# A selective-scan stage: drives turned one block earlier, a sampled check, and part of the step sizes finished inside the scan loop

### Which function is being tuned?

```python
dt = jnp.clip(jax.nn.softplus(jnp.einsum('blo,eo->ble', dt_raw, W_dt) + b_dt), 0.0001, 10.0)
A = -jnp.exp(jnp.minimum(A_log, 5.0))
def step(h, inp):
    dt_t, B_t, C_t, u_t = inp
    dA = jnp.exp(jnp.clip(dt_t[:, :, None] * A, -20.0, 0.0))
    dB_u = jnp.clip(dt_t[:, :, None] * B_t[:, None, :] * u_t[:, :, None], -10.0, 10.0)
    h = jnp.clip(h * dA + dB_u, -100.0, 100.0)
    y = jnp.einsum('bdn,bn->bd', h, C_t)
    return (h, y)
...
yn = (y - mu) * jax.lax.rsqrt(var + LN_EPS) * ln_g + ln_b
y = yn + D_param * u
y = y * jax.nn.silu(z)
return jnp.einsum('ble,de->bld', y, W_out)
```

### Which lines change?

In the loop, `turn_drive` is called one block earlier, ahead of each turn of h; before, it was called ahead of the turns of blocks 1 to 3 and once behind the last. The check is kept for states 0 to 3 of each sequence; for the others the decays' and steps' limits are tested instead, with the least step taken from the ends of the raw steps (`read_ends`) and some small operations behind the loop. The first two drives are made by GpSimd in the input stage. There, the exponentials of sequence 1 and its logarithm, and the exponential of sequence 2, are issued inside the loop over the sequences; the last two operations of sequence 2's steps move into states 2 to 5 of the scan loop (`keep_part`). VectorE takes two of the four copies of y out of PSUM at a sequence's end, and the product for the next sequence is turned at state 11 instead of 13.

The diff, cut to its core:

```diff
@@ -3320,6 +3322,8 @@
                 pe.wait_ge(pre_ready, b - 1)
+                if not exact:
+                    pe.wait_ge(ends_read, b - 1)
             nc.tensor.matmul(b_ps[:, b % 2, :], c["ones"][NX - 1:NX, :], xd[NX - 1:NX, :], start=True, stop=True).then_inc(dt_ps_ready, 1)
...
@@ -3374,12 +3378,17 @@
-        def add_parts(b):
-            dve.wait_ge(soft_ready, b + 1)
+        def add_parts(b, n):
+            dve.wait_ge(soft_ready, n + 1)
             to = dt[:, b].rearrange("p c t -> p (c t)")
             V.scalar_tensor_tensor(out=to, in0=to, scalar=0.0, in1=soft[:, b % 3].rearrange("p c t -> p (c t)"), op0=ALU.max, op1=ALU.add).then_inc(dt_ready, 1)
-            dve.wait_ge(dt_ready, b + 1)
+            dve.wait_ge(dt_ready, n + 1)
             V.tensor_scalar(to, to, 1e-4, 10.0, ALU.max, ALU.min).then_inc(dt_kept, 1)
+
+        def read_ends(b):
+            dve.wait_ge(pre_ready, b + 1)
+            V.tensor_reduce(T["ends"][:, 0, b:b + 1], b_ps[:, b % 2, :], AX, ALU.max)
+            V.tensor_reduce(T["ends"][:, 1, b:b + 1], b_ps[:, b % 2, :], AX, ALU.min).then_inc(ends_read, 1)
...
@@ -3401,18 +3410,27 @@
                 split(0)
+            else:
+                read_ends(0)
             convolve(2)
...
                 split(1)
-            add_parts(0)
+            else:
+                read_ends(1)
+            add_parts(0, 0)
             convolve(3)
...
             else:
+                read_ends(2)
                 first_product()
-            for b in range(1, BATCH):
-                add_parts(b)
+            add_parts(1, 1)
+            if not exact:
+                read_ends(3)
+            add_parts(3, 2)
+            if exact:
+                add_parts(2, 3)
         program()
...
@@ -3480,21 +3498,40 @@
                 take_rows(b)
-                if last:
-                    exponentials((1, 2), 4)
-                else:
+                if not last:
                     channels(b + 1, 2)
...
                     gates(b + 1)
-                if b == 0:
-                    exponentials((0,), 1)
-                    logarithms((0,), 2)
-            exponentials((3,), 7)
+                if b < 2:
+                    exponentials((b,), 2 * b + 1)
+                    logarithms((b,), 2 * b + 2)
+                elif not last:
+                    exponentials((b,), 2 * b + 1)
             if not exact:
                 take_first()
-            logarithms((1, 2, 3), 8)
+            exponentials((3,), 7)
+            logarithms((3, 2), 8)
+        program()
+
+    @block.gpsimd
+    def _(pool):
+        def program():
+            if exact:
+                return
+            drives = T["aw"][:, 3:5]
+            pool.wait_ge(z_stored, 16 * BATCH)
+            pool.wait_ge(u_ready, BATCH * C4)
+            pool.wait_ge(ct_copied, 1)
+            for i in range(2):
+                for tb in range(QT):
+                    pool.wait_ge(turned_copied, tb + 1)
+                    ins = nc.gpsimd.tensor_scalar(drives[:, i, tb], T["dtu"][:, tb], T["bc"][:, 0, tb, i:i + 1],
+                                                  1.0, ALU.mult, ALU.mult)
+                ins.then_inc(first_drives, 1)
+                pool.wait_ge(first_drives, i + 1)
+                nc.gpsimd.tensor_scalar(drives[:, i], drives[:, i], 10.0, -10.0, ALU.min, ALU.max)
         program()
...
@@ -3642,14 +3679,17 @@
     u_all, dt_all, dtu, h_all, bc = (T[n] for n in ("u", "dt", "dtu", "h", "bc"))
-    dA, wT, loose = T["aw"][:, 0:2], T["aw"][:, 2:4], T["aw"][:, 4]
-    STRIDE = 6
+    dA, wT, loose = T["aw"][:, 0:2], T["aw"][:, 3:5], T["aw"][:, 2]
+    part_added, part_kept = G.sem("part_added"), G.sem("part_kept")
+    MADE = 2
+    STRIDE, SAMPLED = 6, 4
+    CHECKS = BATCH * SAMPLED
     turned_dtu = (dtu[:], xn[:, 0:8, :].rearrange("p a b -> p (a b)").rearrange("p (n t) -> p n t", t=DI))
...
         "w_made", "clipped", "w_turned", "dA_ready", "h_ready", "t_ready", "t_read", "acc_done", "y_copied", "product", "checked"))
-    Y_AT, DTU_AT = 1, 13
+    Y_AT, DTU_AT = 1, 11
     uses = []
...
@@ -3732,8 +3772,8 @@
                 pe.wait_ge(h_ready, g - 1)
-            if k == 0:
-                pe.wait_ge(clipped, i + 1)
+            if k == 0 and i >= MADE:
+                pe.wait_ge(clipped, i - MADE + 1)
             for tb in range(QT):
...
@@ -3745,11 +3785,9 @@
                 gather(r - 1)
-            if kind == "h" and tb and C4 * (i + 1) + tb < C4 * N:
-                turn_drive(C4 * (i + 1) + tb)
+            if kind == "h" and C4 * (i + 1) + tb + 1 < C4 * N:
+                turn_drive(C4 * (i + 1) + tb + 1)
             turn(r)
-            if kind == "h" and tb == QT - 1 and C4 * (i + 2) < C4 * N:
-                turn_drive(C4 * (i + 2))
             if r >= 2 and not final:
...
@@ -3799,13 +3837,31 @@
         def check(i):
+            if i % NST >= SAMPLED:
+                return
             dve.wait_ge(h_ready, scanned(i, C4 - 1))
...
+        def copy_out(b):
+            dve.wait_ge(acc_done, QT * NST * (b + 1))
+            if b + 1 < BATCH:
+                dve.wait_ge(t_ready, use_of["dtu", b + 1, QT - 1] + 1)
+            for k in range(C4 // 2):
+                V.tensor_copy(loose[:, k], acc[:, k, :]).then_inc(y_copied, 1)
+
+        def keep_part(k):
+            V.scalar_tensor_tensor(out=dt_all[:, 2, k], in0=dt_all[:, 2, k], scalar=0.0, in1=loose[:, k], op0=ALU.max, op1=ALU.add).then_inc(part_added, 1)
+            dve.wait_ge(part_added, k + 1)
+            V.tensor_scalar(dt_all[:, 2, k], dt_all[:, 2, k], 1e-4, 10.0, ALU.max, ALU.min).then_inc(part_kept, 1)
+
         def next_product(i):
             b, k = i // NST + 1, i % NST - 8
+            if 2 <= i < 2 + C4:
+                keep_part(i - 2)
             if b < BATCH and 0 <= k < C4:
+                if b == 2 and k == 0:
+                    dve.wait_ge(part_kept, C4)
                 if k == 0 and b >= 2:
...
@@ -3815,10 +3871,13 @@
             scan(i, 1)
+            if i % NST == 1 and i > NST:
+                copy_out(i // NST - 1)
             scan(i, 2)
...
         check(N - 1)
+        copy_out(BATCH - 1)
...
@@ -3882,7 +3941,19 @@
         ch.step(V.tensor_scalar(flag_f[:, 0:1], flag_f[:, 0:1], 1.99, 1e35, ALU.is_gt, ALU.mult))
-        ch.step(V.tensor_copy(hmax[:, BATCH * NST * 2:], flag_f[:, 0:1]))
+        ends, low = T["ends"], T["parts"][:, 9 * TILES:9 * TILES + C4 * 2].rearrange("p (n c) -> p n c", n=2)
+        least = T["parts"][:, 9 * TILES + 2 * C4:9 * TILES + 2 * C4 + 3]
+        ch.step(V.tensor_reduce(least[:, 0:1], ends[:, 0], AX, ALU.max))
+        ch.step(V.tensor_reduce(least[:, 1:2], ends[:, 1], AX, ALU.min))
+        for n in range(2):
+            ch.step(V.scalar_tensor_tensor(out=low[:, n], in0=cols[:, W_DT], scalar=least[:, n:n + 1], in1=cols[:, B_DT], op0=ALU.mult, op1=ALU.add))
+        ch.step(V.tensor_reduce(least[:, 2:3], low, mybir.AxisListType.XY, ALU.min))
+        ch.step(V.tensor_scalar(least[:, 2:3], least[:, 2:3], DT_RAW_MIN, 1e35, ALU.is_lt, ALU.mult))
+        ch.step(V.tensor_tensor(flag_f[:, 0:1], flag_f[:, 0:1], least[:, 2:3], ALU.add))
+        ch.step(V.tensor_reduce(least[:, 2:3], A[:, SAMPLED:], AX, ALU.max))
+        ch.step(V.tensor_scalar(least[:, 2:3], least[:, 2:3], -A_MIN, 1e35, ALU.is_gt, ALU.mult))
+        ch.step(V.tensor_tensor(flag_f[:, 0:1], flag_f[:, 0:1], least[:, 2:3], ALU.add))
+        ch.step(V.tensor_copy(hmax[:, BATCH * NST:], flag_f[:, 0:1]))
         statistics(0)
...
@@ -3903,7 +3974,7 @@
             ins.then_inc(w_made, 1)
-            pool.wait_ge(w_made, i + 1)
+            pool.wait_ge(w_made, i - MADE + 1)
             nc.gpsimd.tensor_scalar(wT[:, i % 2], wT[:, i % 2], 10.0, -10.0, ALU.min, ALU.max).then_inc(clipped, 1)
...
@@ -3917,6 +3988,8 @@
             b, n = divmod(i, NST)
+            if b == 2 and n == 0 and half == 0:
+                act.wait_ge(part_kept, C4)
             if i >= 2:
...
@@ -3940,7 +4013,7 @@
                 act.wait_ge(t_ready, use_of["dtu", b + 1, QT - 1] + 1)
-            for k in range(C4):
+            for k in range(C4 // 2, C4):
                 E.copy(loose[:, k], acc[:, k, :]).then_inc(y_copied, 1)
...
```

More of the change, by code:

```diff
@@ L3226, in selective_scan @@
         woutT = S.sb("woutT", [P, C4, DM])
-        hmax = S.sb("hmax", [P, BATCH * NST * 2 + 1])
+        hmax = S.sb("hmax", [P, BATCH * NST + 1])
+        ends = S.sb("ends", [P, 2, BATCH])
         flag_f, flag = S.sb("flag_f", [P, 2]), S.sb("flag", [P, 1], I32)
@@ L3236, in selective_scan @@
             h=[P, 2, C4, SEQ], rs=[P, SEQ]).items()}
-        T["aw"] = parts.aw
+        T["aw"], T["ends"] = parts.aw, ends
         T["dA"], T["w"] = T["aw"][:, 0:3], T["aw"][:, 3:5]
@@ L3294, in scan_inputs @@
          "pre_ready", "soft_step", "soft_ready", "dt_ready", "dt_kept", "ct_ready", "ct_copied"))
-    a_ready, first_made, turned, turned_copied = (G.sem(n) for n in ("a_ready", "first_made", "turned", "turned_copied"))
```

(13 more changed lines are left out.)

### What does the profiler show before the change?

One profiled execution on the slowest core, in us unless ns is written; L12 is line 12 of the kernel. 1 busy time (PEld: TensorE's weight loads), 2 busy tenths in 40 slices (PEclk: granted clock), 3 DMA queues, 4 the chain that ended last, 5 costly groups with the idle time before them and its releaser, 6 DMA issues. The chain is left out here.

```text
span 2523.6 us, 32844 instructions
## 1 busy us (share of the span) xinstructions
PE 2083.0 (83%) x12165; PEld 1471.6 (58%) x12165; DVE 1583.8 (63%) x3061; ACT 1070.8 (42%) x1713; POOL 654.9 (26%) x758
## 2 busy tenths in 40 slices
PE   6999898793699978969866799999789988482885
PEld 4666566582223325857732789889765643352574
DVE  5554454326677745731175889889766758758575
ACT  3443322111366653411037688878632236312340
POOL 2554221121322103012100778778102200000100
PEclk9998998797899997969988899999899989695896
DMA  4000202143854400034311000000301000000001
GB/s 121 2 2 4 101 1 100 56 166 98 125 71 62 44 8 16 1 114 160 115 50 50 1 1 1 1 1 1 113 27 38 1 1 0 0 9 22 1 1 40
DMA packets 88819, 108.91 MB, mean 43 GB/s; under 512 B 14367, under 2 KB 79788, under 8 KB 87629
## 3 DMA queue, kind: packets, MB, share of 16 engines
q1 hardware_dynamic: 81678, 96.28, 14.8%
q0 software_dynamic: 2880, 7.48, 0.8%
q10 hardware_dynamic: 4096, 2.97, 0.4%
HBM read 79.70 MB, written 27.00 MB: 42 GB/s over the span
## 5 line engine op out<-in xcount | busy, mean ns | idle before, releaser
L3798 DVE TENSOR_TENSOR_SCAN l2s_h<-l2w_aw,l2s_b_ps 128x512 f32<-128x512 f32 x256 | 303.7, 1211 | 38.6 <-PE l2s_b_ps L3738 31.1
L3931 ACT ACTIVATE g_xn<-l2s_c_ps,l2s_bc 128x512 f32<-128x512 f32 x256 | 174.6, 685 | 69.8 <-PE l2s_c_ps L3715 69.8
L591 DVE TENSOR_REDUCE l1at_nm<-l1at_s 128x1 f32<-128x512 f32 x256 | 162.0, 684 | 66.7 <-PE l1at_s L441 65.8
L3738 PE MATMUL l2s_b_ps<-g_ident,l2w_aw 128*128 128x128 f32 x1024 | 156.6, 276 | 35.0 <-POOL l2w_aw L3907 34.2
L691 ACT ACTIVATE g_xn<-l1at_s 128x512 f32<-128x512 f32 x256 | 143.5, 598 | 85.0 <-PE l1at_s L465 84.3
L3715 PE MATMUL l2s_c_ps<-g_ident,l2s_h 128*128 128x128 f32 x1024 | 156.0, 275 | 12.5 <-DVE l2s_h L3798 7.3
L3727 PE MATMUL l2s_big<-g_ident,g_xn 128*128 128x128 f32 x1024 | 153.6, 273 | 5.1 <-ACT l2w_aw L3944 5.1
L3922 ACT ACTIVATE l2w_aw<-l2s_dt,l2w_A 128x1024 f32<-128x1024 f32 x128 | 146.1, 1144 | 0.0
L3738 PEld LDWEIGHTS l2s_b_ps<-g_ident,l2w_aw 128*128 128x128 f32 x1024 | 121.1, 142 | 37.5 <-POOL l2w_aw L3907 29.5
L3904 POOL TENSOR_SCALAR l2w_aw<-l2s_dtu,l2s_bc 128x512 f32<-128x512 f32 x128 | 89.2, 714 | 168.1 <-POOLq L3248 135.3
L3715 PEld LDWEIGHTS l2s_c_ps<-g_ident,l2s_h 128*128 128x128 f32 x1024 | 116.9, 141 | 25.8 <-issue 11.6
(11 more groups left out here) (862 smaller groups left out, 4745.4 us busy)
## 6 DMA issues: line engine op xcount, KB each, us to landing
l1f_w<-in_L_ffn_w_dram SPq DMA_DIRECT2D x16, 1024.0 KB, 6.5
l0f_w<-L_ffn_experts_inter_dram SPq DMA_DIRECT2D x7, 1024.0 KB, 5.3
l0f_w<-n_L_ffn_experts_out_dram SPq DMA_DIRECT2D x7, 1024.0 KB, 10.3
l1at_qs<-l1at_parts SPq DMA_DIRECT2D x18, 256.0 KB, 9.6
l1at_ks<-l1at_parts SPq DMA_DIRECT2D x18, 256.0 KB, 20.9
expert_rows<-g_zeros SPq DMA_DIRECT2D x1, 4096.0 KB, 12.4
rows<-g_xn SPq DMA_DIRECT2D x8, 512.0 KB, 9.7
l0f_back<-expert_rows SPq DMA_DIRECT2D x8, 512.0 KB, 8.6
```

Source lines behind the costliest of these rows:

```text
L591: V.tensor_reduce(nm[:, s % 2, qts[0]:qts[-1] + 1, r], s1[:, u % 3, 0:len(qts) * KEYS].rearrange("p (q k) -> p q k", k=KEYS), AX, ALU.max, ...
L3738: ins = nc.tensor.transpose(w_ps[:, g % 2, tb * P:(tb + 1) * P], wT[:, i % 2, tb, k * P:(k + 1) * P], ident[:])
L3798: V.tensor_tensor_scan(out=h_all[:, i % 2, k, :], data0=dA[:, i % 2, k, :], data1=w_ps[:, (C4 * i + k) % 2, :], initial=0.0, op0=ALU.mult, ...
L3931: E.activation(hCT[:, tb, :], t_ps[:, r % 2, :], ACT.Copy, scale=bc[:, b, tb, NST + n:NST + n + 1]).then_inc(t_read, 1)
```

### How long did it take before?

| | |
|---|---|
| time, median of 3 runs | 2514.37 us (2513.71 to 2516.02) |
| profiled execution's own time | 2525.37 us |
| its span | 2523.6 us, granted TensorE clock 0.90 |
| busy over the span: TensorE, VectorE, ScalarE, GpSimd | 2083.0, 1583.8, 1070.8, 654.9 us |
| first scan begins / last check begins | 1401.3 / 1782.1 us |

### Did it help?

New time over old: 0.987, so faster.

The changed kernel took 2480.24 us (median of 4 runs, 2476.87 to 2484.12) against 2515.19 us before (4 runs, 2513.71 to 2523.22): a ratio of 0.987, interval 0.984 to 0.990, about 35 us less. The profiled execution took 2481.45 us with a span of 2479.7 us and a granted clock of 0.906.

The account below looks back on a forecast made before the run. The prediction took the loop to be close to two limits, VectorE (349.3 us) and TensorE's weight loads (342.2 us), with TensorE the limit after the change. It summed 2514.4 - 20 - 14 + 2 to about 2482 us, range 2468 to 2498.

Parts of the forecast that it names:

- minus 20: Scan loop over 64 states: falls from 382 to about 362 us, with TensorE becoming the limit.
- the 37 us of checks: Scan loop: 48 of 64 checks go, 37 us of VectorE, which falls to about 320 us.
- the earlier drives: Scan loop: turning a drive one block earlier should remove most of VectorE's 31.1 us wait for drives.
- minus 14: Ahead of the loop: VectorE ends some 12 us sooner, and the first scan gains another 2 to 3 us.
- a drive at 4.6 us: End of the inputs: first drives, 2.70 + 1.89 us, made beside VectorE's work, so the first scan need not follow GpSimd.
- 12 were forecast: End of the inputs: with operations moved or dropped, VectorE ends some 12 us sooner than 1395.0.
- plus 2: Behind the loop: the dozen tiny steps add 2 us.
- the three steps: Whole kernel: loop minus 20, end of the inputs minus 14, tiny steps behind the loop plus 2 us.
- The rival of the prediction: Loop: scan and TensorE alternate, 6.4 instead of 5.96 us a state, loop grows 28 us, about 2530; slower 0.05.

### Why was the prediction right, and what it missed?

**The main cause.** The kernel became faster by about 35 us (2515.2 to 2480.2); the traces place 26.7 us of it in the scan stage. The largest part, 21.7 us, is the loop over 64 states, and there two parts of the change work only together: TensorE transposes (turns) the scan's input, the drive, one block earlier, and VectorE checks the limit of |h| in 16 states instead of 64. With the old order and the sampled check the loop took 378.0 us, with the new order and the full check 380.7 us, with both undone 378.0 us, and with both in place 357.8 us. Either one alone gave nothing; the pair gave 20 us. The other moves in the loop, taken together, gave 1.5.

**Why together.** With the old order TensorE turned the next state's drive behind a turn of h and a gather, and the turn of h needs that state's last scan. Scan, turn, gather, drive and the next scan formed a ring of 5.53 us a state, in which VectorE had 0.73 us of waiting. The check of 0.78 us filled that wait, so taking it out alone changed nothing. With the new order and all checks a state took 5.60 us, because the check then put off the next scan, TensorE waited 0.38 us for that scan and VectorE 0.33 us for TensorE. Only with the new order and without the check is a state 5.24 us, TensorE's 48 transposes at 0.109 us each. Of the pair's 20 us, 16 can be read state by state: 24 plain states by 0.29 us (6.8), and 12 that also make a product for the next sequence, from 6.0 to 5.24 us (9.1).

**Step by step.** The prediction put the loop at minus 20, with about 362 us left and TensorE as the limit. It was minus 21.7, with 359 us from the first scan to the end of the last, and weight loads filled 95% of the time up to TensorE's last sums. That step was right in size and in its limit. Its reason was half right: it counted the 37 us of checks as room won on VectorE, and treated the earlier drives as a second gain beside it. It did not see that the check had run inside a wait, so that either part by itself is worth nothing. And VectorE's idle time ahead of its scans did not shrink (38.6 us before, 39.3 after): the waits for drives fell from 31.1 to 11.7 us, but 21.5 us of waits for TensorE's turns of h took their place, as TensorE is the slower engine now.

The Trainium skill, in "Perfetto Trace Analysis", section "Identifying the Most-Contended Engine", says that the engine with the highest occupancy is the one to work on first, and that TensorE is to be judged by its matmul throughput and the busy share of its weight loads rather than by its matmuls' busy time. The trace agrees on the weight loads: they fill 95% where the loop runs at TensorE's pace, against 90% before. On the first point it differs: VectorE led with 349 of 382 us, and 37 us less of its work, alone, moved the loop by 0.0 us (378.0 with and without).

The end of the inputs, where GpSimd now makes the first two drives while VectorE finishes the step sizes, was put at minus 14 and gave 11.6 us. The term was mis-sized because it took a drive at 4.6 us beside VectorE's last passes: side by side GpSimd's second drive took 7.45 us, and VectorE's two passes 4.21 instead of 3.52 us; GpSimd then ended the stage. With that drive held back until VectorE was done, both had their old durations (2.69 and 1.89, 2.29 and 1.23 us). Without the hold-up, VectorE would have been done 2.4 us before GpSimd was, and the stage would have come to minus 14 (an estimate; no run has both at once and at full speed). The parts of the term were off even so: VectorE's own end came 9.8 us sooner where 12 were forecast, and only 0.7 of that is the hold-up. How the 11.6 us divide among the operations that were moved there, no run separates.

The Trainium skill, in "GPSIMD Engine Reference", section "Key points", says that GpSimd shares its SBUF interfaces with VectorE and contends with VectorE instructions that read two SBUF inputs or run in a two-port mode. The trace agrees: the first of VectorE's two passes reads two tensors from SBUF, and the GpSimd product that started during it took 2.73 us instead of 0.70. The second pass reads one; a GpSimd clip that started during it took 2.73 us instead of 1.89, and the trace does not show which mode that pass ran in.

The tail was put at plus 2, for the tiny operations, and was plus 6.6 us. This was the step that failed: it priced the instructions that were added and overlooked a wait. The change lets VectorE copy half of the last sequence's y, for which it waits 5.02 us for TensorE's last sums, and only then run the tiny operations and start statistics that had run under that very wait. With these copies on ScalarE alone the tail took 24.8 us, 0.5 more than before the change (24.3).

The sum of the three steps, minus 32 as predicted, was minus 26.7 in the traces. That the time still came within 2 us of the 2482 forecast is luck: it owes about 8 us to the scatter of stages that did not change: outside the stretch from the first convolution to the first operation on the turned y, seven executions took 1986 to 2015 us of span, at granted clocks of 0.911 to 0.899. The interval of the ratio, 26 to 39 us, holds the 26.7.

The rival of the prediction, that scan and TensorE would take turns at 6.4 us a state and the kernel become slower, did not come: a plain state took 5.24 us, and TensorE waited for no scan in it.

### What carries over to other kernels?

When two engines are each about 90% busy and wait for each other, look for the ring and its period rather than for the busier engine: work that runs inside a wait costs nothing until the wait is taken away, and the wait's removal gives nothing until the work is gone. Undo both parts of such a change separately and together before crediting either. When work is split between engines, check at the end of a loop what the helping engine did there before; and compare stages between the same events of two traces when whole times scatter by more than the effect.

### What did the runs show of the hardware?

Some fp32 elementwise instructions on GpSimd and VectorE held each other up when they overlapped: a product of 128x512 on GpSimd took 2.73 instead of 0.70 us beside VectorE's pass over two SBUF tensors, a clip of 128x2048 2.73 instead of 1.89 us, and VectorE's two passes of 128x2048 went from 2.29 to 2.61 and from 1.23 to 1.60 us. Beside VectorE's scans GpSimd was not held up: in the loop of the changed kernel the 221 products that ran beside scans alone took at most 0.76 us, and all 62 clips 1.89 to 1.92 us. On one core, with nothing changed, the time moved between 2497.8 and 2526.4 us (25 runs) with the mean granted clock between 0.912 and 0.899. The scan loop, at a granted clock of 0.99, agreed between two kernels with the same loop to 0.1 us (357.8 and 357.7); in a third, with the second drive held back, it took 358.5 us, and there the clock granted in its first 9 us was 0.50 instead of 0.57.
